# GpSimd gathers 96 of the 128 rows of one chunk per block, SyncE loads the other 32 one by one

## The chip, the core and the metric

The kernel runs on one core of a Trainium2 chip. The metric is the device time of one execution in microseconds. All times below are of the kernel as it stands before the change.

## What is computed

A graph with 6,250 nodes of 256 features and 200,000 edges, sorted by destination, goes through two graph convolutions, a linear attention beside them, and a mixture of eight experts. Only the convolutions matter for this change: each edge fetches the row of its source node, and the rows are summed at the destinations.

```python
def _gcn_conv(x, edge_index, edge_weight, W, b):
    ...
    norm = dis[row] * ew * dis[col]
    h = x @ W.T
    msg = h[row] * norm[:, None]
    out = jax.ops.segment_sum(msg, col, num_segments=n)
    return out + b
...
def _L0_gnn_ref(x, edge_index, edge_weight, ...):
    ...
    x = _block(x, edge_index, edge_weight, ln6_g, ln6_b, W6, b6)
    x = _block(x, edge_index, edge_weight, ln7_g, ln7_b, W7, b7)
    return x @ Wp.T + bp
...
    x = x + _L0_gnn_ref(...) + _L0_mix_ref(...)
    x = x + _L0_ffn_ref(...)
```

## The kernel before

**Blocks and chunks.** The 6,250 nodes make 49 blocks of 128 destinations (`W`), the edges 1,563 chunks of 128 (`NCH`), 32 chunks to a block (`CH`). A block multiplies its 32 chunks and two on each side (36 uses, `USES`, in groups of four): TensorE takes the 128 gathered rows of a chunk from a slot of `gs` (32 slots of 128x256 f32), multiplies them by a 128x128 matrix in `ss`, which VectorE writes (`scatter_group`), and adds the uses up in PSUM bank 0 (`messages`). Each use counts `main_used` up by one, and its end is what lets a slot be written again. The first use of a block is that of chunk -2, so chunk n is use n+2 (counted from 0).

**Two layers.** Layer 0 (`window1`, once for each block) runs the first convolution beside the attention, layer 1 (`window2`) the second one beside the experts and the gate. Both visit the 49 blocks in order; the middle ones are the body of a hardware loop on every engine. Some 240 us of preparation stand ahead, and a part between the layers (`over`) treats blocks with too many chunks.

**Who brings the rows.** GpSimd issues one indirect DMA for each chunk (`gathers`, L612): the numbers in one column of `src_row` name the 128 rows of the table `h1_d` (layer 0) or `h2_d` (layer 1) in HBM, and each gather waits on `main_used` until the slot is free. In layer 0 three chunks of each block (10 to 12, `STASH`) don't go that way: they were gathered from `x` ahead and stored in order, and SyncE loads them with one plain DMA (`stash_load`, L353). So GpSimd issues 29 gathers per block in layer 0 and 32 in layer 1.

**SyncE's program.** SyncE issues all plain DMAs, in the order in which they are written; a wait holds up all that stands behind it. Its loop of layer 0 (L442 to L466): the next piece of expert weights (L443), `hself` (L446), the low ids `slo` (L349), the store of `x1` (L452), `u2` (L453), `u1` (L457), the stash (L353, after the 15th use of the block), then, when `h2` is done, three stores (L461, L462, L465). Its loop of layer 1 (`block2`): `u2` (L505), the store of a finished block of the output from `u8` (L507, after `facc`, the count of the experts' sums), `hself` (L509, after the block's sum in PSUM was read, `acc_read`), `u1` (L511).

**What waits for the output's store.** `u8` is also the buffer into which VectorE adds the experts of the next block. VectorE's program of layer 1 has eight slots k in each `window2`; in slot 6 it stands at

```python
dve.wait_ge(s["out_stored"], 16 * (w + 1))                                    # L1485
dve.tensor_scalar(mask_c[:, :], mask_n[:, :], 1.0 / (H_UP * W_UP), ...)        # L1486
dve.tensor_tensor(u8[:, :], wide(4), u4[:, :], ALU.add).then_inc(s["facc"], 1) # L1488
```

The store of the same number w is the one that SyncE issues at L507 in the same block, after the sum of slot 5 (L1426). Behind that wait stand on VectorE `hidden_low` of slot 7 (L1432, which TensorE's `expert_out` waits for), the next block's matrices (L1281) and the read of bank 0 (L1501, `acc_read`), after which TensorE may start the next block.

Of the kernel before, what the change touches and what calls it, by code (L numbers as in the profile page):

```python
# [20 lines left out]
I32 = mybir.dt.int32  # L21
# [3 lines left out]
P = 128  # L25
N_NODES, N_EDGES, D = 6250, 200000, 256
KB = D // P
W = -(-N_NODES // P)
# [4 lines left out]
CH = 32  # L33
# [5 lines left out]
SLOTS = CH  # L39
S_SLOTS = 18  # L40
STASH, STASH_AT = 3, 10
STAGES, STAGE_SET, FIRST_STASH = 16, 4, 8
NSTASH = STASH * W
EARLY_STASH, LOW_IDS_AT = 16, 32
# [62 lines left out]
def gps_kernel(nc, x, src_cols, dst_cols, ew_cols, dst_rows, vecs, W6T, W7T, WpT, Wq, Wk, Wv, Wm, W1, W2,  # L107
               ln_cols, mix_cols, Wg, bg, eW, eb1, eb2, out):
    with ExitStack() as ctx:
# [20 lines left out]
        stash_d = nc.dram_tensor("stash_d", [NSTASH * P, D], F32).ap()  # L130
        slo_d = nc.dram_tensor("slo_d", [NSTASH, P], F32).ap()
        self2_d = nc.dram_tensor("self2_d", [(W + 2) * P, D], F32).ap()

        def rows(table, block):
            return table[bass.ds(block * P, P), :]
# [183 lines left out]
        def chunk_turn(layer, w, n):  # L319

            early = staged(n) if n < STAGES else 0
            if STASH_AT <= n < STASH_AT + STASH:
                return early + w
            return early + layer * (W if n < LAST_CH else W - 1) + w

        @block.sync
        def _(sp):
# [24 lines left out]
            def stash_load(w):  # L352
                sp.dma_start(gs[:, STASH_AT:STASH_AT + STASH, :],  # L353
                             stash_d[bass.ds(w * (STASH * P), STASH * P), :].rearrange("(j p) d -> p j d", p=P)
                             ).then_inc(s["stash_in"], 16)

            def h1_rows(table, t, n, done):
                sp.dma_start(table[(t + 1) * P:(t + n + 1) * P, :].rearrange("(t p) d -> p t d", p=P),  # L358
                             xh[:, t:t + n, :]).then_inc(done, 16)
# [27 lines left out]
            sp.dma_start(bgr[:, :], bg.to_broadcast([P, NE])).then_inc(s["later_in"], 16)  # L387
            sp.dma_start(eb1c[:, :, :], eb1).then_inc(s["later_in"], 16)
            sp.dma_start(eb2r[:, :], eb2).then_inc(s["later_in"], 16)
            sp.wait_ge(s["weights_set"], 3)  # L390
            sp.dma_start(slo_d[0:P, :], slo_rows[:, 0, :]).then_inc(s["blank_out"], 16)
            sp.dma_start(slo_d[P:NSTASH, :], slo_rows[0:NSTASH - P, 1, :]).then_inc(s["blank_out"], 16)
# [28 lines left out]
            def over(turn, table):  # L421

                n = over_count(sp)
                base = (turn - 1) * n
                with sp.Fori(0, n, 1) as t:
                    sp.wait_ge(s["over_links"], over_step(turn, n, t, OVER_BLOCK))
                    sp.sem_inc(s["gate"], 1)
                    r0 = sp.snap(sp.value_load(over_cell[0:1, CELL_BLOCK:CELL_BLOCK + 1], min_val=0, max_val=W) * P + P)
                    sp.dma_start(over_old[:, :], table[bass.ds(r0, P), :]).then_inc(s["over_old"], 16)
                    sp.wait_ge(s["over_links"], over_step(turn, n, t, OVER_SUM))  # L430
                    sp.dma_start(table[bass.ds(r0, P), :], over_new[:, :]).then_inc(s["over_out"], 16)
                    sp.wait_ge(s["over_out"], (base + t) * 16 + 16)
                    sp.sem_inc(s["gate"], 1)

            sp.wait_ge(s["self1_out"], 16 * (W // XG + 1))
            over(1, self1_d)
            sp.dma_start(hself[:, :], rows(self1_d, 1)).then_inc(s["self_in"], 16)
            def window1(w, first=False, last=False):
                before, here, after, piece = w * P - P, w * P, (w + 1) * P, w * EW_STEP
                if not isinstance(w, int):  # L440
                    before, here, after, piece = (sp.snap(v) for v in (before, here, after, piece))
                sp.wait_ge(s["ew_low"], w)  # L442
                sp.dma_start(ew_in[:, :], eW[:, bass.ds(piece, EW_STEP)]).then_inc(s["experts_in"], 16)  # L443
                if not first:
                    sp.wait_ge(s["acc_read"], w)
                    sp.dma_start(hself[:, :], self1_d[bass.ds(after, P), :]).then_inc(s["self_in"], 16)  # L446
                if not last:
                    sp.wait_ge(s["look_ps"], w + 1)
                    low_ids(w + 1 if isinstance(w, int) else sp.snap(w + 1))
                if not first:  # L450
                    sp.wait_ge(s["x1_done"], w)
                    sp.dma_start(x1_d[bass.ds(before, P), :], u5[:, :]).then_inc(s["x1_out"], 16)  # L452
                sp.dma_start(u2[:, :], x[bass.ds(here, P), :]).then_inc(s["other_in"], 16)  # L453
                if not last:
                    sp.wait_ge(s["xn1_tp"], w + 1)
                    sp.wait_ge(s["xn_kept"], w + 1)
                    sp.dma_start(u1[:, :], x[bass.ds(after, P), :]).then_inc(s["row_in"], 16)  # L457
                    sp.wait_ge(s["main_used"], w * USES + (STASH_AT + STASH + SIDE + S_SLOTS))
                    stash_load(w + 1 if isinstance(w, int) else sp.snap(w + 1))
                sp.wait_ge(s["h2_done"], w + 1)  # L460
                sp.dma_start(h2_d[bass.ds(here, P), :], u4[:, :]).then_inc(s["h2_out"], 16)  # L461
                sp.dma_start(self2_d[bass.ds(here, P), :], u4[:, :]).then_inc(s["h2_out"], 16)  # L462
                if not first:
                    sp.wait_ge(s["r_done"], w)
                    sp.dma_start(r_d[bass.ds(here, P), :], u6[:, :]).then_inc(s["r_out"], 16)  # L465
# [29 lines left out]
            def r_tile(w):  # L495
                sp.wait_ge(s["x3_done"], w)
                sp.dma_start(u2[:, :], rows(r_d, w)).then_inc(s["other_in"], 16)

            def block2(w, first=False):
                here, nxt, nxt2 = w * P, (w + 1) * P, (w + 2) * P  # L500
                if not isinstance(w, int):
                    here, nxt, nxt2 = (sp.snap(v) for v in (here, nxt, nxt2))
                if not first:
                    sp.wait_ge(s["x3_done"], w)
                    sp.dma_start(u2[:, :], r_d[bass.ds(here, P), :]).then_inc(s["other_in"], 16)  # L505
                sp.wait_ge(s["facc"], (NE + 1) * (w + 1))
                sp.dma_start(out[bass.ds(here, P), :], u8[:, :]).then_inc(s["out_stored"], 16)  # L507
                sp.wait_ge(s["acc_read"], W + w + 1)
                sp.dma_start(hself[:, :], self2_d[bass.ds(nxt2, P), :]).then_inc(s["self_in"], 16)  # L509
                sp.wait_ge(s["x2_done"], w + 2)  # L510
                sp.dma_start(u1[:, :], x1_d[bass.ds(nxt, P), :]).then_inc(s["row_in"], 16)  # L511

            block2(0, first=True)
            with sp.Fori(1, W) as w:
                block2(w)
            r_tile(W)
            out_tile(W)
            out_tile(W + 1)
# [6 lines left out]
        def _(pool):  # L525
# [75 lines left out]
            def gathers(layer, table):  # L601
                pool.wait_ge(s["table"], layer + 1)
                over(layer + 1, table)
                for c in range(NCH):
                    g, n = layer * W + c // CH, c % CH
                    if stashed(layer, n):
                        continue
                    if n >= CH - SIDE:
                        pool.wait_ge(s["main_used"], g * USES + (n - (CH - SIDE)) + 1 + S_SLOTS)
                    elif g:  # L610
                        pool.wait_ge(s["main_used"], (g - 1) * USES + n + SIDE + 1 + S_SLOTS)
                    pool.indirect_dma_start(  # L612
                        gs[:, n, :], None, table[:, :],
                        bass.IndirectOffsetOnAxis(ap=src_row[:, c:c + 1], axis=0),
                        element_offset=P * D).then_inc(s[f"main_in{n}"], 16)

            pool.wait_ge(s["tab_set"], OVER_TABLES)
# [902 lines left out]
        def _(pe):  # L1520
# [9 lines left out]
            def mm(out_ap, lhsT, rhs, first, last, **kw):  # L1530
                return pe.matmul(out_ap, lhsT, rhs, start=first, stop=last, **kw)  # L1531
# [141 lines left out]
            def messages(layer, w, k, uses=USES):  # L1673

                pe.wait_ge(s["main_set"], (layer * W + w) * USES + (k * U + U))
                for u in range(k * U, min(k * U + U, uses)):
                    ahead, n = divmod(u - SIDE, CH)
                    if stashed(layer, n):
                        pe.wait_ge(s["stash_set"], w + 1)
                    elif u >= SIDE:  # L1680
                        pe.wait_ge(s[f"main_in{n}"], (chunk_turn(layer, w, n) + (ahead + 1)) * 16)
                    m = mm(acc, ss[:, u % S_SLOTS, :], gs[:, n, :], u == 0, True, skip_group_check=True)
                    m.then_inc(s["main_used"], 1 if u + 1 < uses else USES - u)

# [248 lines left out]
```

## Time and profile before

| | us |
|---|---|
| three executions | 4044.83, 4049.66, 4049.95 (median 4049.66) |
| the profiled execution, its time | 4045.60 |
| its span, first to last instruction | 4043.9 |
| layer 0, from the first block to the last of 49 (L443 on SyncE) | 248.0 to 1984.2 |
| layer 1, from the first block to the last of 49 (L507 on SyncE) | 2065.5 to 3986.3 |

Busy time over the span: TensorE's matmuls 92%, VectorE 65%, GpSimd 74%, ScalarE 32%. SyncE computes nothing and isn't counted as busy; what it does is read from its DMA issues and its register instructions one by one. Busy shares are averages over stages with different limits, so the stages are looked at apart; a wait is read from what ended an engine's idle time, and an engine that is idle may still set the pace of another through the order of its queue.

### The profile page before, as it was taken

How to read it: one execution, taken by the hardware profiler on the slowest of the kernel's cores; microseconds unless marked ns; L12 is line 12 of the kernel's file. 1: busy time of each engine (PE TensorE's matmuls, PEld its weight loads, DVE VectorE, ACT ScalarE, POOL GpSimd, SP SyncE). 2: the span in 40 equal slices, each digit the busy share in tenths (PEclk: the TensorE clock that was granted, in tenths of full speed). 3: DMA queues.
4: the chain of work that ended last, by engine and by line, in shares of the span. 5: the costliest groups of instructions: out<-in, count | busy, mean ns of one | idle time of the engine just before them, and what ended most of it. 6: DMA issues, size and time to landing. Idle time of an engine off the chain costs nothing.

```text
span 4043.9 us, 90462 instructions
## 1 busy us (share of the span) xinstructions
PE 3713.7 (92%) x27277; PEld 3093.0 (76%) x27277; DVE 2620.4 (65%) x9622; ACT 1287.2 (32%) x3560; POOL 2995.9 (74%) x3162
## 2 busy tenths in 40 slices
PE   4968888899888998998899999999999999999999
PEld 3756766676666766676678888888888888888887
DVE  7847666666666666666756666666666666666664
ACT  3712222222222222222233333333333333333334
POOL 7767777777777777777677777777777777777773
PEclk9979998998899889889899999999999999999999
DMA  9775554455545555555443434444444444434442
GB/s 311 240 234 151 155 154 146 145 154 154 146 145 154 153 146 146 153 154 146 126 120 118 121 116 119 116 119 117 119 116 118 116 118 117 118 116 118 117 118 63
DMA packets 309764, 567.26 MB, mean 140 GB/s; under 512 B 65193, under 2 KB 208580, under 8 KB 309700
## 3 DMA queue, kind: packets, MB, share of 16 engines
q0 software_dynamic: 150144, 410.19, 35.8%
q1 hardware_dynamic: 159556, 156.37, 11.7%
q8 instruction: 21, 0.34, 0.0%
q14 instruction: 43, 0.35, 0.0%
HBM read 500.30 MB, written 66.00 MB: 140 GB/s over the span
## 4 chain that ended last, share of the span: by engine, by line
PE 72%; DMA 13%; DVE 5%; issue 4%; POOL 3%; SPq 1%; ACT 1%; DVEq 1%; POOLq 0%
PE bank L1531 70%; DMA gs<-h_d,src_row 12%; POOL gs L612 3%; PE bank L1564 2%; DVE ss L1281 2%; SPq L358 0%; SPq L334 0%; DVEq L1281 0%; DMA experts<-in_x 0%; DVE rstd L871 0%; DVE rstd L870 0%; DVE rstd L872 0%; SPq L346 0%; DVE st L879 0%; DMA self_d<-experts 0%
## 5 line engine op out<-in xcount | busy, mean ns | idle before, releaser
L612 POOL DMA_INDIRECT gs<-h_d,src_row x2979 | 2841.8, 954 | 907.5 <-issue 549.0
L1531 PE MATMUL bank<-gs,ss 128*128 128x256 f32 x7028 | 1866.0, 403 | 206.6 <-DMA gs<-h_d,src_row 157.7
L1531 PEld LDWEIGHTS bank<-gs,ss 128*128 128x128 f32 x7028 | 1280.2, 196 | 597.1 <-DMA gs<-h_d,src_row 313.8
L1281 DVE TENSOR_SCALAR ss<-iw,dst_all,ew_all 128x128 f32<-128x128 f32 x3514 | 978.6, 362 | 73.7 <-PE bank L1531 59.8
L851 ACT ACTIVATE bank<-bank,eb1c 128x128 f32<-128x128 f32 x1616 | 450.3, 341 | 696.7 <-PE bank L1531 684.5
L1531 PE MATMUL bank<-w,experts 128*128 128x128 f16 x9696 | 608.7, 219 | 0.0
L1531 PEld LDWEIGHTS bank<-w,experts 128*128 128x128 f16 x9696 | 572.7, 98 | 40.3 <-issue 16.6
L1531 PE MATMUL bank<-experts,w 128*128 128x256 f16 x4848 | 587.9, 273 | 6.7 <-DVE w L1432 6.3
L1432 DVE SCALAR_TENSOR_TENSOR w<-bank,w 128x512 f16<-128x512 f32 x404 | 278.4, 689 | 483.5 <-ACT w L854 483.5
L1531 PEld LDWEIGHTS bank<-experts,w 128*128 128x128 f16 x4848 | 459.2, 98 | 64.8 <-DVE w L1432 7.7
L1426 DVE SCALAR_TENSOR_TENSOR u<-bank,mask_c,u 128x256 f32<-128x256 f32 x404 | 193.1, 478 | 113.4 <-PE bank L1531 111.4
L854 ACT ACTIVATE w<-bank 128x512 f16<-128x512 f32 x404 | 241.3, 597 | 12.8
L767 ACT ACTIVATE u<-bank,dis 128x256 f32<-128x256 f32 x50 | 23.7, 474 | 533.4 <-PE bank L1531 533.4
L1564 PE MATMUL bank<-ident,u 128*128 128x128 f32 x626 | 113.6, 277 | 33.3 <-DVE over_new L1071 19.1
L1531 PE MATMUL bank<-w,zT 128*128 128x256 f32 x396 | 136.0, 479 | 0.9 <-ACT zT L736 0.5
L834 ACT COPY xT<-bank 128x256 f32<-128x256 f32 x50 | 18.6, 372 | 340.7 <-PE bank L1564 291.7
L1343 DVE TENSOR_SCALAR t_a<-bank 128x256 f32<-128x256 f32 x49 | 20.8, 425 | 162.6 <-PE bank L1531 162.6
L1249 DVE TENSOR_TENSOR prod<-bank,ohhi 128x441 f32<-128x441 f32 x49 | 30.3, 619 | 147.5 <-PE bank L1531 147.5
L1564 PEld LDWEIGHTS bank<-ident,u 128*128 128x128 f32 x626 | 82.3, 143 | 53.4 <-issue 27.4
L761 ACT ACTIVATE gs<-gs,vals 128x255 f32<-128x255 f32 x147 | 77.4, 589 | 135.6 <-DVE vals L1253 135.6
L1531 PEld LDWEIGHTS bank<-w,zT 128*128 128x128 f32 x396 | 98.7, 250 | 22.1 <-ACT zT L726 0.9
L870 DVE TENSOR_TENSOR rstd<-rstd 128x1 f32<-128x1 f32 x591 | 94.9, 161 | 22.9 <-DVE rstd L868 0.3
(318 smaller groups left out, 3363.1 us busy)
## 6 DMA issues: line engine op xcount, KB each, us to landing
gs<-h_d,src_row POOLq DMA_INDIRECT x2979
gs<-stash_d SPq DMA_DIRECT2D x49, 384.0 KB
hself<-self_d SPq DMA_DIRECT2D x99, 128.0 KB
u<-in_x SPq DMA_DIRECT2D x98, 128.0 KB
slo<-slo_d SPq DMA_DIRECT2D x49, 192.0 KB, 4.2
ew_in<-in_eW SPq DMA_DIRECT2D x49, 168.0 KB, 4.1
out<-u SPq DMA_DIRECT2D x51, 128.0 KB
h_d<-u SPq DMA_DIRECT2D x50, 128.0 KB
```

The source lines that it names most:

```text
L612: pool.indirect_dma_start(gs[:, n, :], None, table[:, :], bass.IndirectOffsetOnAxis(ap=src_row[:, c:c + 1], axis=0), element_offset=P * D) ...
L761: act.activation(row, row, ACT.Identity, scale=vals[:, j, 0:1], bias=vals[:, j, 1:2])
L767: act.activation(u4[:, :], wide(7), ACT.Copy, scale=dis[:, bass.ds(w, 1)]).then_inc(s["h2_done"], 1)
L851: act.activation(hid[e % 2][:, j, :], hid[e % 2][:, j, :], ACT.Gelu, scale=1.0 / (Z_UP * W_UP), bias=eb1c[:, e, j:j + 1]).then_inc(s["act_ ...
L854: act.activation(hT_part[e % 2][0][:, :, :], hid[e % 2], ACT.Copy, scale=H_UP).then_inc(s["h_high"], 1)
L870: ch.link(dve.tensor_tensor(t, y, y, ALU.mult))
L1249: dve.tensor_tensor(prod[:, :, :].rearrange("p (j a) w -> p j a w", j=STASH), found, ohhi[:, :, :].unsqueeze(2).to_broadcast([P, STASH, 3, ...
L1281: m = dve.tensor_scalar(ss[:, u % S_SLOTS, :], iw[:, :], dst_all[:, c], ew_all[:, c], ALU.is_equal, ALU.mult)
L1426: dve.scalar_tensor_tensor(out=u8[:, :], in0=wide((7, 5)[e % 2]), scalar=mask_c[:, e:e + 1], in1=u8[:, :], op0=ALU.mult, op1=ALU.add).then ...
L1432: dve.scalar_tensor_tensor(out=hT_part[e % 2][1][:, :, :], in0=hid[e % 2], scalar=H_UP, in1=hT_part[e % 2][0][:, :, :], op0=ALU.mult, op1= ...
L1531: return pe.matmul(out_ap, lhsT, rhs, start=first, stop=last, **kw)
L1564: m = pe.transpose(half(b)[:, k, :], src[:, k * P:(k + 1) * P], ident[:, :])
```

## The change

In each block but the first of a layer, chunk 13 (`TAIL_AT`) is brought in two parts: GpSimd's gather names its first 96 rows only, and SyncE loads rows 96 to 127. For that the 32 row numbers of that chunk of every block are copied once to a table in HBM (`src_tail`). In each block SyncE, once the slot is free (the 16th use of the block before), reads eight of the numbers into registers, checks each against its bounds, and issues a DMA of one 1 KB row for each, cut into 16 pieces of 64 bytes; four times over. TensorE waits for `tail_in` ahead of that chunk's use. In layer 0 this (`tail_rows`) stands behind `stash_load` and ahead of the three stores, in layer 1 behind the load of `u2` and ahead of the output's store. It runs 48 times in each layer.

```diff
+TAIL_AT, TAIL_ROWS, TAIL_STEP, SPREAD = STASH_AT + STASH, 32, 8, 16
...
+        src_tail = nc.dram_tensor("src_tail", [W, TAIL_ROWS], I32).ap()
...
+            def tail_rows(layer, table, w):
+
+                sp.wait_ge(s["main_used"], (layer * W + w - 1) * USES + (TAIL_AT + SIDE + 1 + S_SLOTS))
+                sp.sem_inc(s["gate"], 1)
+                for i in range(0, TAIL_ROWS, TAIL_STEP):
+                    _, found = nc.values_load_multi_w_load_instructions(
+                        src_tail[bass.ds(w, 1), i:i + TAIL_STEP], engines=[mybir.EngineType.SP], min_val=0, max_val=N_NODES - 1)
+                    for j, r in enumerate(found):
+                        row = P - TAIL_ROWS + i + j
+                        sp.dma_start(gs[row:row + 1, TAIL_AT, :].rearrange("p (a n) -> p a n", a=SPREAD),
+                                     table[bass.ds(r + P, 1), :].rearrange("p (a n) -> p a n", a=SPREAD)
+                                     ).then_inc(s["tail_in"], 16)
+
...
+                sp.dma_start(src_tail.rearrange("w i -> i w"),
+                             src_cols[P - TAIL_ROWS:P, :].rearrange("i (w c) -> i w c", c=CH)[:, :, TAIL_AT]
+                             ).then_inc(s["tail_in"], 16)
...
+            sp.wait_ge(s["tail_in"], 16)
             sp.dma_start(hself[:, :], rows(self1_d, 1)).then_inc(s["self_in"], 16)
...
                     stash_load(w + 1 if isinstance(w, int) else sp.snap(w + 1))
+                    tail_rows(0, h1_d, w + 1 if isinstance(w, int) else sp.snap(w + 1))
                 sp.wait_ge(s["h2_done"], w + 1)
...
-            def block2(w, first=False):
+            def block2(w, first=False, last=False):
...
                     sp.dma_start(u2[:, :], r_d[bass.ds(here, P), :]).then_inc(s["other_in"], 16)
+                if not last:
+                    tail_rows(1, h2_d, w + 1 if isinstance(w, int) else sp.snap(w + 1))
                 sp.wait_ge(s["facc"], (NE + 1) * (w + 1))
                 sp.dma_start(out[bass.ds(here, P), :], u8[:, :]).then_inc(s["out_stored"], 16)
...
+                    rows = P - TAIL_ROWS if n == TAIL_AT and g % W else P
                     pool.indirect_dma_start(
-                        gs[:, n, :], None, table[:, :],
-                        bass.IndirectOffsetOnAxis(ap=src_row[:, c:c + 1], axis=0),
+                        gs[0:rows, n, :], None, table[:, :],
+                        bass.IndirectOffsetOnAxis(ap=src_row[0:rows, c:c + 1], axis=0),
...
+                    if n == TAIL_AT and (not isinstance(w, int) or w):
+                        pe.wait_ge(s["tail_in"], (layer * (W - 1) + w) * (16 * TAIL_ROWS) + 16)
                     m = mm(acc, ss[:, u % S_SLOTS, :], gs[:, n, :], u == 0, True, skip_group_check=True)
```

What this makes of SyncE's program can be read in the order of its instructions (a name before the arrow is what is written, behind it what is read; ISA is a register instruction; xN counts equal ones in a row). First the loop of layer 1, from its branch on, before the change:

```order
L514 UNCONDITIONAL_BRANCH
L505 ISA [waits x3_done]
L505 DMA u<-r_d 128x256
L506 ISA
L507 DMA out<-u 128x256 [waits facc]
L508 REGISTER_ALU
L509 ISA [waits acc_read]
L509 DMA hself<-self_d 128x256
L511 ISA [waits x2_done]
L511 DMA u<-x_d 128x256
L514 REGISTER_ALU
L514 COMPARE_AND_BRANCH
```

and the same loop's start with the change (its lines are numbered as in the changed file: L526 is L505 of before):

```order
L537 UNCONDITIONAL_BRANCH
L526 ISA [waits x3_done]
L526 DMA u<-r_d 128x256
L361 ISA
L364 TENSOR_LOAD src_tail_ptr [waits main_used]
L364 ISA
L364 REGISTER_ALU
L364 TENSOR_LOAD src_tail
L364 ISA x16
L368 ISA
L368 DMA gs<-h_d 1x256
L368 ISA
```

Four such pieces stand there: each loads the table's address from HBM (`src_tail_ptr`), adds the block's place to it, loads eight numbers, checks them with 16 instructions and issues eight rows with two each (ISA, DMA). The output's store (now L530) comes after the 32nd row:

```order
L368 ISA
L368 DMA gs<-h_d 1x256
L368 ISA
L368 DMA gs<-h_d 1x256
L529 REGISTER_ALU
L530 DMA out<-u 128x256 [waits facc]
L531 REGISTER_ALU
L532 ISA [waits acc_read]
L532 DMA hself<-self_d 128x256
```

The second place is SyncE's loop of layer 0, where the last of the 32 rows now stands between the stash and the stores (L482, L483, L486 are L461, L462, L465 of before):

```order
L368 DMA gs<-h_d 1x256
L368 ISA
L368 DMA gs<-h_d 1x256
L482 DMA h_d<-u 128x256 [waits h2_done]
L483 DMA self_d<-u 128x256
L486 DMA r_d<-u 128x256 [waits r_done]
L489 REGISTER_ALU
L489 COMPARE_AND_BRANCH
```

Ahead of the change the same stores followed the stash directly:

```order
L457 DMA u<-in_x 128x256 [waits xn_kept,xn1_tp]
L458 ISA
L353 ISA [waits main_used]
L353 DMA gs<-stash_d 128x3x256
L461 DMA h_d<-u 128x256 [waits h2_done]
L462 DMA self_d<-u 128x256
L465 DMA r_d<-u 128x256 [waits r_done]
```

In both loops all of SyncE's later DMAs of the block have moved behind the 32 rows; no other engine's instructions changed their order.

## Rows read from the trace of the kernel before

**Rows 1.** Two stages (0, 1): length, PE PEld DVE ACT POOL busy, PEclk, DMA, GB/s.
```profile
247.00:1984.00 1737.00, 1543.73 (x7246) 1190.04 (x7245) 1174.32 (x4806) 406.33 (x1054) 1317.70 (x1377) 0.90 0.51 150
2040.00:3985.00 1945.00, 1930.21 (x18215) 1710.78 (x18216) 1215.11 (x4035) 730.34 (x2140) 1472.99 (x1550) 1.00 0.41 118
```

**Rows 2.** The view of waits, GpSimd's gathers: us in total, times, longest.
```profile
POOL gs L612 <- issue: 549.0, 1802, 0.3
...
POOL gs L612 <- PE bank L1531: 358.5, 1177, 0.3
```

**Rows 3.** The gather's line: ns min/median/max, first and last start in us.
```profile
L612 POOL DMA_INDIRECT gs<-h_d,src_row x2979: 942/946/1682, 217.8 to 3987.6; - x199
```

**Rows 4.** The output's store in layer 1 (columns as in rows 3).
```profile
L507 SPq DMA_DIRECT2D out<-u x49: 343/355/362, 2065.5 to 3986.3; - x49
```

**Rows 5.** The same store of one block, in SyncE's timeline: start, us, line.
```profile
2861.55 0.35 SPq L507 DMA_DIRECT2D out<-u  x1
```

**Rows 6.** TensorE's timeline, the same block of layer 1: start, us, matmuls.
```profile
2837.10 1.99 PE L1531 MATMUL bank<-gs,ss 128*128 128x256 f32 x8
...
2850.43 1.89 PE L1531 MATMUL bank<-gs,ss 128*128 128x256 f32 x8
...
2874.36 2.78 PE L1531 MATMUL bank<-experts,w 128*128 128x256 f16 x24
2876.98 1.34 PE L1531 MATMUL bank<-gs,ss 128*128 128x256 f32 x5
```

**Rows 7.** VectorE's timeline, the same block: slot 5's sum, then slots 6 and 7.
```profile
2861.05 0.47 DVE L1426 SCALAR_TENSOR_TENSOR u<-bank,mask_c,u 128x256 f32<-128x256 f32 x1
...
2866.92 0.17 DVE L1486 TENSOR_SCALAR mask_c<-mask_n 128x8 f32<-128x8 f32 x1 [0.28 <-PE bank L1531]
...
2867.46 0.48 DVE L1426 SCALAR_TENSOR_TENSOR u<-bank,mask_c,u 128x256 f32<-128x256 f32 x1
2870.04 0.69 DVE L1432 SCALAR_TENSOR_TENSOR w<-bank,w 128x512 f16<-128x512 f32 x1 [2.10 <-ACT w L854]
```

**Rows 8.** SyncE's loads of a register and their check (columns as in rows 3).
```profile
L428 SPq TENSOR_LOAD <-over_cell x2: 269/272/274, 241.3 to 2025.7; - x2
L428 SPq FUSED_REGOPS  x2: 164/164/164, 241.6 to 2026.0; - x2
L428 SPq SEQ_ASSERT  x2: 18/18/18, 241.8 to 2026.3; - x2
...
L304 SPq TENSOR_LOAD <-over_cell x2: 282/374/466, 240.1 to 2024.8; - x2
```

**Rows 9.** SyncE's issue of one load, and one addition of registers (same columns).
```profile
L453 SPq DMA_DIRECT2D u<-in_x x49: 332/333/733, 248.9 to 1994.1; - x49
...
L430 SPq ALU_OP  x2: 37/42/48, 242.5 to 2026.9; - x2
```

**Rows 10.** The store of L431 (128x256, SBUF to HBM), from issue to landing.
```profile
DMA to landing us min/median/max: 1.8/2.2/2.5
```

**Rows 11.** SyncE's timeline in a block of layer 0: its first and last stretch.
```profile
1029.76 0.36 SPq L461 DMA_DIRECT2D h_d<-u  x1
...
1032.72 0.33 SPq L349 DMA_DIRECT2D slo<-slo_d  x1
1039.90 0.36 SPq L452 DMA_DIRECT2D x_d<-u  x1
1040.44 0.33 SPq L453 DMA_DIRECT2D u<-in_x  x1
...
1041.59 0.38 SPq L353 DMA_DIRECT2D gs<-stash_d  x1
```

**Rows 12.** Between the layers: TensorE's timeline (idle in brackets), then that stretch (columns of rows 1).
```profile
2040.43 0.66 PE L1564 MATMUL bank<-ident,u 128*128 128x128 f32 x2 [6.81 <-DVE u L1413]
...
2038.80:2045.70 6.90, 5.27 (x31) 4.61 (x32) 3.13 (x13) 2.09 (x6) 5.07 (x7) 0.51 0.43 123
```

**Rows 13.** The queue of SyncE's DMAs, from the page: packets, MB, share of 16 engines.
```profile
q1 hardware_dynamic: 159556, 156.37, 11.7%
```

More of the change, by code:

```diff
@@ L389, in _ @@
             sp.dma_start(eb2r[:, :], eb2).then_inc(s["later_in"], 16)
+            with nc.allow_non_contiguous_dma(reason="one chunk of each block"):
+                sp.dma_start(src_tail.rearrange("w i -> i w"),
+                             src_cols[P - TAIL_ROWS:P, :].rearrange("i (w c) -> i w c", c=CH)[:, :, TAIL_AT]
+                             ).then_inc(s["tail_in"], 16)
             sp.wait_ge(s["weights_set"], 3)
@@ L513, in _ @@
             block2(0, first=True)
-            with sp.Fori(1, W) as w:
+            with sp.Fori(1, W - 1) as w:
                 block2(w)
+            block2(W - 1, last=True)
             r_tile(W)
```

## The prediction

> **What bounds the kernel now.** First I split the span by stage [rows 1]: layer 0 takes 1737 us for 48 blocks, 36.2 us each, and layer 1, counted by its output stores [rows 4], (3986.3 - 2065.5) / 48 = 40.0 us each. Then I look for the engine that never rests. TensorE's matmuls fill 1543.73 of 1737 us in layer 0 and 1930.21 of 1945 in layer 1, but the view of waits shows GpSimd idle for at most 0.3 us ahead of any gather, whether "issue" or TensorE is named as releaser [rows 2]: with 0.946 us for a gather [rows 3] it issues one every 1.25 us, so 29 take 36.2 us and 32 take 39.9 us. GpSimd sets the pace of both layers; in layer 1 TensorE has nearly no room behind it. SyncE, the engine that gets the new work, has long waits, so the question is what is queued behind that work, and when it is needed.
>
> For this I lay one block of layer 1 side by side. TensorE starts it at 2837.10 and ends its 16th use at 2850.43 + 1.89 = 2852.32 [rows 6]; only then may SyncE begin the 32 rows. VectorE ends slot 5's sum at 2861.52 and SyncE stores the output at 2861.55 [rows 5, 7]. At 2866.92 VectorE runs L1486, which stands behind the wait on that very store [rows 7]. A store of this size lands 2.2 us after its issue [rows 10]. So between the 16th use and the last moment at which the output's store may be issued without harm there are 2866.92 - 2852.32 - 2.3 = **12.3 us**.
>
> **The change part by part.**
>
> *GpSimd.* 96 of 2,979 gathers name 96 rows in place of 128. If the time goes by rows, each saves a quarter of 0.946 us, 0.24 us; if it is fixed, nothing. That is 0 to 23 us over both layers, as long as GpSimd sets the pace. By what follows it no longer does, and I take 0.
>
> *SyncE, 32 rows of a block.* A row is a register instruction, a move and a DMA. From L452's issue at 1039.90 (0.36 us) to L453's at 1040.44 lie 0.18 us of such instructions and gaps [rows 11], the issue of L453 itself takes 0.333 us [rows 9]: 0.52 us per row. That was measured with 128 rows to the DMA; one row in 16 pieces could be a little cheaper, which I leave aside. A check is 0.164 + 0.018 us and two gaps of some 0.04 us that the starts show, 0.26 us [rows 8]. No row shows a register load from HBM, or of eight words. A single word from SBUF takes 0.272 us in SyncE's loop and up to 0.466 us outside it [rows 8]. I take 0.272 for the first word and, less an instruction's own 0.042 us [rows 9], 0.23 for each further one: 0.50 us for the two words of the address and 1.88 for the eight numbers, 2.46 us with two gaps. Their address costs two register instructions, 0.18 us as above. A quarter of the work is 8 x 0.52 + 8 x 0.26 + 2.46 + 0.18 = 8.88 us, the whole **35.5 us per block**. If a load brings all its words in one trip (0.272 us and a gap, twice), a quarter is 7.04 and the whole 28.2 us; at 0.466 us for each of ten words it is 11.16 and 44.6 us. I keep these as the ends.
>
> The Trainium skill (Runtime: NRT & Kernel Launch, section Instruction fetch mechanics) puts a register load at about 200 ns per register even in bulk. By that the work would be an estimated 34.0 us per block and the whole time 5125 us; no row here shows such a load.
>
> *Layer 1.* 35.5 us don't fit into 12.3. The output's store is late, VectorE stands at L1485, and with it all that is behind: the matrices of the next block, slot 7's `hidden_low`, `acc_read`. TensorE runs out of work soon after. A block then goes round a new loop: its start to the 16th use, 15.2 us [rows 6]; the 32 rows, 35.5; SyncE's store and its landing, 2.3 [rows 10]; then from L1486 to the next block's start. That last stretch took 2876.98 - 2866.92 = 10.1 us, but TensorE did other work in it which is now done during the wait. What remains is 1.0 us to the end of L1426, 0.69 for L1432 [rows 7], 2.78 for the two experts' matmuls [rows 6] and some 0.5 for the hand-overs: 5.0 us. Last, TensorE now idles about 17 us per block. After 6.81 us of idling between the layers it started at 2040.43 and was at 0.51 of its clock (1.2 GHz) until 2045.70 [rows 12]: 5.3 us at half speed lose 2.6. Sum: 15.2 + 35.5 + 2.3 + 5.0 + 2.6 = 60.6 us against 40.0, +20.6 us in 48 blocks, **+989 us**.
>
> *Layer 0.* Behind the 32 rows stand three stores, the expert weights, `hself` and `slo`. SyncE's own work in a block is two stretches, 1029.76 to 1033.05 and 1039.90 to 1041.97, 3.3 + 2.1 us [rows 11], 5.6 with the register instructions ahead of each. 35.5 + 5.6 = 41.1 us don't fit into 36.2, and SyncE becomes the pace: +4.9 us in 48 blocks, **+236 us**. Up to 30.6 us the rows would cost nothing here. That `slo`, `hself` and the weights come later costs nothing more as long as SyncE's queue is the pace; if one is late for ScalarE, some us per block come on top, which the range takes in.
>
> *The rest.* 96 x 32 x 16 = 49,152 small packets join a queue whose packets took 11.7% of 16 x 4044 us / 159,556, 47 ns each [rows 13]: 145 us on each engine over the whole run, beside a DMA share of 0.51 and 0.41 [rows 1]. They are hidden, since the rows are issued far more slowly than that. Copying the numbers once is 1,568 packets at most, 5 us beside the preparation's other transfers: 0. TensorE's one more wait per block is passed by the time it comes, except in layer 0, where it is the wait on SyncE already counted.
>
> **The sum.** The profiled execution took 4045.6 us, 4.1 less than the median of the three: 4045.6 + 989 + 236 = 5271, so **5270 us**.
>
> **The rivals.**
>
> *The loads are one trip each.* 28.2 us per block: layer 0 stays at 36.2 us, layer 1 comes to 53.3: 4045.6 + 48 x 13.3 = 4684 us. For it: a load is one instruction. Against it: nothing in the trace has more than one word.
>
> *Each word is dear.* 44.6 us: layer 0 at 50.2, layer 1 at 69.7 us, together 6144 us. For it: HBM is farther than the SBUF that the rows show.
>
> *Only SyncE's queue counts.* If VectorE's wait were met from an earlier store, layer 1 would stay GpSimd's, and only layer 0's 236 us would be left: 4282 us. Against it: the store has the number of the wait, and lands 3 us ahead of it today.
>
> *The rows hide, and the kernel is faster.* If SyncE's work ended within 12.3 us, that is 0.38 us for a row with all that belongs to it, both layers would follow GpSimd and gain 0.24 us in 96 blocks: 4023 us. Against it: the issue alone takes 0.333 us. The Trainium skill (DMA: Bandwidth & Descriptors, section Issuing engines are not separate DMA queues) holds that issuing from several engines saves only the sequencer's time to issue, usually small beside the DMA. By that rule this rival would win; here the issue of a 1 KB row is as dear as one of 128 KB, and the rows speak against it.
>
> **How the numbers follow.** My forecast, rows of 31 to 41 us per block, gets 0.62, the cheap loads 0.16, the dear ones 0.17, layer 0 alone 0.03, the faster kernel 0.02. The range goes from 30.5 us per block (55.6 us in layer 1, layer 0 unchanged: 4045.6 + 749 = 4795, with some catching up 4780) to 42.5 us (layer 0 +11.9, layer 1 +27.6: 5942, say 5950); what it leaves out are most of the cheap and about half of the dear loads and the two small cases. Faster or slower by over 0.2%, about 8 us, is what a measurement of this kernel can tell from no change: faster 0.02, same 0.01, slower 0.97.
>
> **What would show it.** In the profile after, TensorE's idle time in layer 1 should be some 17 us per block, VectorE's longest wait should be the one ahead of L1486, ended by the output's DMA, and the time from a block's first row DMA to its last should be some 33 us on SyncE. GpSimd's gathers should wait for TensorE by far more than 0.3 us. Layer 1 should be near 2900 us, layer 0 near 1970. I would be wrong if VectorE passed L1486 without a wait, if the register loads were below 0.62 us or above 4.7 us per quarter, or if a row took far less than 0.5 us on SyncE.

## The result and the profile after

| | us |
|---|---|
| before, median of four executions | 4049.37 (4044.83 to 4049.95) |
| with the change, median of four executions | 4849.24 (4844.66 to 4850.85) |
| ratio, with its 95% interval | 1.197 (1.196 to 1.199) |
| the profiled execution, its time and its span | 4848.8 and 4847.1 |
| forecast, with its range | 5270 (4780 to 5950) |

The change costs 800 us. The direction and the two places were forecast; the size was half too large, 1225 us of extra time where 803 came (4848.8 - 4045.6, one profiled execution against the other). The time lies in the forecast's range, near its lower end, and nearer to the rival of cheap loads (4684) than to 5270. In the changed file the lines have moved: L507 (the output's store) is L530, L1486 is L1511, L1426 is L1451, L1432 is L1457, L612 is L637, L461 is L482, and TensorE's L1531 is L1556. The rows are issued at L368, their numbers loaded and checked at L364.

I read the page first: the chain that ended last, which before the change went through TensorE for 72% of the span and through SyncE for 1%, now goes through SyncE for 55% (its shares by engine, then by line).

```profile
SPq 55%; PE 23%; issue 17%; DMA 2%; DVE 2%; ACT 1%; DVEq 0%; POOLq 0%
SPq L364 30%; PE bank L1556 22%; SPq L368 20%; DMA out<-u 2%; DVE w L1457 1%; PE bank L1589 0%; SPq L355 0%; SPq L336 0%; SPq L466 0%; SPq L472 0%; SPq L486 0%; SPq L463 0%; SPq L483 0%; SPq L482 0%; SPq L351 0%
```

On this chain, loading and checking the numbers (L364) is 30% of the span and issuing the rows (L368) another 20%. The view of waits (us in total, times, longest) tells who pays.

```profile
POOL gs L637 <- PE bank L1556: 1052.5, 1055, 16.0
...
DVE mask_c L1511 <- DMA out<-u: 932.9, 48, 20.0
...
PE bank L1556 <- DVE w L1457: 651.5, 54, 14.1
...
PE bank L1556 <- DMA gs<-h_d: 346.2, 48, 8.8
```

GpSimd, which before never waited over 0.3 us [rows 2], now waits up to 16 us for TensorE to free a slot. VectorE waits at L1511 in all 48 blocks of layer 1, 19.4 us on average, for the store of the output. TensorE waits for VectorE in layer 1 and, 7.2 us in each of 48 blocks, for the rows themselves in layer 0. The two stages follow, with the columns of [rows 1]. The first stretch ends where SyncE begins its last rows of layer 0, the second runs from its first rows of layer 1 to its last ones. So what compares with [rows 1] is the period of a block given below, and not these lengths.

```profile
247.00:2068.00 1821.00, 1406.86 (x7176) 1232.07 (x7176) 1155.10 (x4754) 410.12 (x1041) 1320.42 (x1380) 0.90 0.49 143
2164.00:4745.00 2581.00, 1948.98 (x17828) 1706.27 (x17826) 1176.05 (x3932) 714.09 (x2094) 1463.11 (x1537) 0.88 0.30 88
```

From SyncE's first load of one block to that of the next, a block takes 38.5 us in layer 0 (36.2 before) and 54.5 us in layer 1 (40.0 before): 48 x 2.3 + 48 x 14.5 = 806 us, against the 803 measured. Layer 1 has seven eighths of it.

In the blocks of layer 0 SyncE has no wait left. Its timeline, from the stores of one block to those of the next, is full (start, us, line):

```profile
1057.34 0.38 SPq L482 DMA_DIRECT2D h_d<-u  x1
...
1062.67 0.38 SPq L355 DMA_DIRECT2D gs<-stash_d  x1
1068.39 27.02 SPq L368 DMA_DIRECT2D gs<-h_d  x32
1095.50 0.38 SPq L482 DMA_DIRECT2D h_d<-u  x1
```

From the first store to the stash's end are 5.7 us of its own work, 6.0 with the gaps; the 5.3 us from there to the first row are loads and checks of the first eight numbers, and the rest are rows.

One block of layer 1 shows the loop. SyncE (start, us, line; the 32 rows stand as one group):

```profile
3256.10 27.05 SPq L368 DMA_DIRECT2D gs<-h_d  x32
3283.35 0.38 SPq L530 DMA_DIRECT2D out<-u  x1
3290.81 0.37 SPq L532 DMA_DIRECT2D hself<-self_d  x1
```

VectorE, in the brackets its idle time:

```profile
3285.12 0.17 DVE L1511 TENSOR_SCALAR mask_c<-mask_n 128x8 f32<-128x8 f32 x1 [19.50 <-DMA out<-u]
```

TensorE, from its last work ahead of the wait to the 16th use of the next block:

```profile
3269.68 3.67 PE L1556 MATMUL bank<-gs,ss 128*128 128x256 f32 x16
3286.86 4.34 PE L1556 MATMUL bank<-experts,w 128*128 128x256 f16 x24 [13.51 <-DVE w L1457]
3291.04 1.89 PE L1556 MATMUL bank<-gs,ss 128*128 128x256 f32 x8
...
3304.02 1.89 PE L1556 MATMUL bank<-gs,ss 128*128 128x256 f32 x8
```

The last row goes out at 3283.15, the store of the output 0.2 us behind it, VectorE goes on at 3285.12, TensorE at 3286.86 after 13.51 idle us, the next block starts at 3291.04, and its 16th use ends at 3304.02 + 1.89 = 3305.91, from where SyncE may load the next numbers. In sum 14.9 (start to 16th use) + 31.8 (the rows' work) + 1.9 (store and landing) + 5.9 (L1511 to the next block) = 54.5 us.

What SyncE does for a row is seen by line: ns min/median/max, first and last start.

```profile
L364 SPq TENSOR_LOAD <-src_tail x384: 1037/1088/2179, 256.7 to 4750.8; - x192
L364 SPq TENSOR_LOAD <-src_tail_ptr x376: 986/1132/3026, 290.0 to 4749.6; - x188
L364 SPq FUSED_REGOPS  x3448: 37/147/166, 258.9 to 4753.8; - x192
L364 SPq SEQ_ASSERT  x3072: 18/18/23, 259.1 to 4754.0; - x192
...
L368 SPq FUSED_REGOPS  x3072: 46/46/56, 260.9 to 4757.0; - x192
L368 SPq DMA_DIRECT2D gs<-h_d x3072: 224/225/322, 261.1 to 4757.1; - x192
```

The load of eight numbers takes as long as that of the two words of an address, 1.09 and 1.13 us. A row takes 0.417 us from one issue to the next, 0.225 of it the DMA's issue, its check 0.25 us. A block's work is then 8 loads x 1.1 + 32 x 0.25 + 32 x 0.417 = 8.8 + 8.0 + 13.3 = 30.1 us; with the gaps and the address 32.5 us are measured in layer 0 and 31.8 in layer 1 (medians, first load's start to last row's end). The other side of the trade is GpSimd's line:

```profile
L637 POOL DMA_INDIRECT gs<-h_d,src_row x2979: 911/946/1287, 218.1 to 4747.0; - x199
```

The median is that of the 128-row gathers; those of 96 rows take 0.915 us, 0.03 us less.

### The profile page after: what moved, and what is told of

It reads as the page before. It is cut to its first block, busy times and chain, and to the rows that moved or that the text cites. A ratio compares the mean times of both kernels' runs of the same rounds, so it can differ in the third digit from the quotient of the medians.

```text
span 4847.1 us, 107609 instructions
## 1 busy us (share of the span) xinstructions
PE 3656.8 (75%) x27277; PEld 3184.4 (66%) x27277; DVE 2604.9 (54%) x9622; ACT 1297.0 (27%) x3560; POOL 2995.6 (62%) x3162
## 3 DMA queue, kind: packets, MB, share of 16 engines
q1 hardware_dynamic: 167284, 159.54, 10.4%
## 4 chain that ended last, share of the span: by engine, by line
SPq 55%; PE 23%; issue 17%; DMA 2%; DVE 2%; ACT 1%; DVEq 0%; POOLq 0%
SPq L364 30%; PE bank L1556 22%; SPq L368 20%; DMA out<-u 2%; DVE w L1457 1%; PE bank L1589 0%; SPq L355 0%; SPq L336 0%; SPq L466 0%; SPq L472 0%; SPq L486 0%; SPq L463 0%; SPq L483 0%; SPq L482 0%; SPq L351 0%
## 5 line engine op out<-in xcount | busy, mean ns | idle before, releaser
L637 POOL DMA_INDIRECT gs<-h_d,src_row x2979 | 2842.9, 954 | 1638.7 <-PE bank L1556 1052.5
L1556 PE MATMUL bank<-gs,ss 128*128 128x256 f32 x7028 | 1684.3, 386 | 377.7 <-DMA gs<-h_d 346.2
L1556 PEld LDWEIGHTS bank<-gs,ss 128*128 128x128 f32 x7028 | 1298.7, 193 | 567.4 <-DMA gs<-h_d 358.9
L1556 PE MATMUL bank<-experts,w 128*128 128x256 f16 x4848 | 660.6, 294 | 651.5 <-DVE w L1457 651.5
L1556 PEld LDWEIGHTS bank<-experts,w 128*128 128x128 f16 x4848 | 491.8, 105 | 755.9 <-DVE u L1451 655.1
L1306 DVE TENSOR_SCALAR ss<-iw,dst_all,ew_all 128x128 f32<-128x128 f32 x3514 | 979.0, 354 | 14.9 <-DVE iw L1311 6.5
L1556 PE MATMUL bank<-w,experts 128*128 128x128 f16 x9696 | 608.7, 219 | 0.0
L1556 PEld LDWEIGHTS bank<-w,experts 128*128 128x128 f16 x9696 | 572.7, 98 | 40.4 <-issue 16.6
L1511 DVE TENSOR_SCALAR mask_c<-mask_n 128x8 f32<-128x8 f32 x50 | 8.7, 174 | 934.1 <-DMA out<-u 932.9
L1457 DVE SCALAR_TENSOR_TENSOR w<-bank,w 128x512 f16<-128x512 f32 x404 | 277.6, 687 | 390.1 <-ACT w L879 390.1
L1451 DVE SCALAR_TENSOR_TENSOR u<-bank,mask_c,u 128x256 f32<-128x256 f32 x404 | 192.8, 477 | 52.9 <-PE bank L1556 50.9
L1384 DVE SCALAR_TENSOR_TENSOR experts<-ew_in,experts 128x336 f32 (+1 forms) x49 | 24.9, 509 | 362.0 <-ACT experts L817 362.0
L817 ACT ACTIVATE experts<-ew_in 128x336 f32 (+1 forms) x49 | 23.6, 483 | 602.2 <-DMA ew_in<-in_eW 602.2
L1556 PEld LDWEIGHTS bank<-nT,w 128*128 128x128 f32 x784 | 172.8, 323 | 9.5 <-ACT nT L803 0.9
L1556 PE MATMUL bank<-nT,w 128*128 128x128 f32 x784 | 169.4, 406 | 0.5 <-ACT nT L803 0.5
```

The source lines that it names most:

```text
L637: pool.indirect_dma_start(gs[0:rows, n, :], None, table[:, :], bass.IndirectOffsetOnAxis(ap=src_row[0:rows, c:c + 1], axis=0), element_off ...
L1306: m = dve.tensor_scalar(ss[:, u % S_SLOTS, :], iw[:, :], dst_all[:, c], ew_all[:, c], ALU.is_equal, ALU.mult)
L1451: dve.scalar_tensor_tensor(out=u8[:, :], in0=wide((7, 5)[e % 2]), scalar=mask_c[:, e:e + 1], in1=u8[:, :], op0=ALU.mult, op1=ALU.add).then ...
L1457: dve.scalar_tensor_tensor(out=hT_part[e % 2][1][:, :, :], in0=hid[e % 2], scalar=H_UP, in1=hT_part[e % 2][0][:, :, :], op0=ALU.mult, op1= ...
```

## The experiments

The theory that went into them (A in the expectations) names T, SyncE's time for a block's rows: a block of layer 0 takes the larger of 36.2 us and T + 6.0, one of layer 1 the larger of 40.0 us and T + 22.7, since T stands in one loop with the output's store. The main rival (B) is a cost per row, wherever the row stands. Further questions were what a load costs (by the trip or by the word), and whether GpSimd saves anything. In the table T is the median of a run's blocks and the block their mean period; where the store stands between the rows, T holds it too. In the run with layer 1 only, layer 0's period is that of the loads of expert weights (247.9 to 1987.8 us, 48 blocks).

| run | time us | before us | ratio (95%) | T us | block, layer 0 / 1, us |
|---|---|---|---|---|---|
| layer 0 only | 4149.76 | 4048.00 | 1.025 (1.022 to 1.028) | 32.5 / none | 38.4 / 40.0 |
| layer 1 only | 4748.25 | 4048.00 | 1.173 (1.170 to 1.177) | none / 31.5 | 36.2 / 54.6 |
| 24 rows | 4415.91 | 4048.00 | 1.091 (1.088 to 1.094) | 24.6 / 23.7 | 36.3 / 47.7 |
| 16 rows | 4054.72 | 4054.96 | 1.000 (0.999 to 1.001) | 16.7 / 15.8 | 36.4 / 40.1 |
| no checks | 4415.01 | 4048.59 | 1.091 (1.089 to 1.093) | 24.5 / 23.4 | 36.2 / 47.6 |
| 16 numbers a load | 4590.81 | 4054.96 | 1.132 (1.130 to 1.134) | 29.5 / 28.3 | 36.2 / 51.3 |
| store ahead | 4149.49 | 4048.00 | 1.025 (1.022 to 1.028) | 32.5 / 33.5 | 38.5 / 40.0 |
| store ahead, 16 numbers a load | 4052.27 | 4054.96 | 0.999 (0.998 to 1.000) | 29.5 / 31.7 | 36.3 / 40.1 |
| gather of 96 alone | 4053.11 | 4054.96 | 1.000 (0.999 to 1.001) | none | |
| gather of 32 alone | 4046.78 | 4048.59 | 1.000 (0.999 to 1.001) | none | |

**One layer at a time.** Layer 0 only: SyncE's rows, the shorter gather and TensorE's wait are left to layer 0.

```diff
-                if not last:
-                    tail_rows(1, h2_d, w + 1 if isinstance(w, int) else sp.snap(w + 1))
...
-                    rows = P - TAIL_ROWS if n == TAIL_AT and g % W else P
+                    rows = P - TAIL_ROWS if n == TAIL_AT and g % W and not layer else P
```

> Only layer 0 has the 32 rows on SyncE; layer 1 gathers all 128. Theory A (SyncE's time in its queue: a block of layer 0 takes the larger of 36.2 us and the rows' 32.5 plus 6.0 us of SyncE's other work, a block of layer 1 the larger of 40.0 and the rows' 31.8 plus 22.7 us of the round through the output's store): 48 x 2.3 = 112 us more than before, near 4160 us. Rival B (each row costs by its traffic and its wait, wherever it stands, so both layers pay the same): half of the 800 us, near 4450 us.

Layer 1 only is the mirror of it: the call in `window1` is taken out.

```diff
                     stash_load(w + 1 if isinstance(w, int) else sp.snap(w + 1))
-                    tail_rows(0, h1_d, w + 1 if isinstance(w, int) else sp.snap(w + 1))
```

> Only layer 1 has the 32 rows on SyncE. A: 48 x 14.5 = 695 us more than before, near 4745 us, with a block of layer 1 at 54.5 us and one of layer 0 at 36.2. B: near 4450 us.

102 and 700 us, together the 800 of the whole change. The same 48 x 32 rows cost seven times as much in layer 1 as in layer 0, so no price per row describes them, and B falls. With layer 1 alone, its wait is as long as with both:

```profile
DVE mask_c L1510 <- DMA out<-u: 921.9, 48, 20.2
```

**Fewer rows.** `TAIL_ROWS` is 24, then 16, in place of 32.

```diff
-TAIL_AT, TAIL_ROWS, TAIL_STEP, SPREAD = STASH_AT + STASH, 32, 8, 16
+TAIL_AT, TAIL_ROWS, TAIL_STEP, SPREAD = STASH_AT + STASH, 24, 8, 16
```

> 24 rows on SyncE, 104 on GpSimd. A: the rows take 24 us, layer 0 is back at 36.2 us per block, layer 1 at 23.9 + 22.7 = 46.6: 48 x 6.6 = 317 us, near 4365 us. B: three quarters of 800 us, near 4650 us.

> 16 rows on SyncE, 112 on GpSimd. A: the rows take 16 us, so 16 + 22.7 = 38.7 us is below layer 1's 40.0 and layer 0 is far from its limit: no difference from before, within 10 us of 4049. B: half of 800 us, near 4450 us.

16 rows cost nothing, 24 rows 368 us: the cost has a threshold, as A has and B has not. For 16 rows VectorE still waits for the store, 4.0 us in each block, and GpSimd keeps its pace all the same:

```profile
POOL gs L637 <- issue: 554.7, 1819, 0.3
...
POOL gs L637 <- PE bank L1556: 353.6, 1160, 0.3
...
DVE mask_c L1511 <- DMA out<-u: 191.4, 48, 4.8
```

So a wait of VectorE at L1511 isn't yet a loss. By the loop it becomes one where 22.7 us + T passes 40.0 us, at T = 17.3 us; that point is an estimate from the changed kernel's 22.7, and the runs show no loss at T = 15.8 and one at 23.4. The 24 rows took 50 us more than A said, 1.0 us per block: their loop was 47.7, T + 24.0 and not T + 22.7. A block of that run shows most of it (VectorE, then TensorE):

```profile
3227.09 0.17 DVE L1511 TENSOR_SCALAR mask_c<-mask_n 128x8 f32<-128x8 f32 x1 [11.84 <-DMA out<-u]
```

```profile
3228.84 5.30 PE L1556 MATMUL bank<-experts,w 128*128 128x256 f16 x24 [5.84 <-DVE w L1457]
3233.93 1.95 PE L1556 MATMUL bank<-gs,ss 128*128 128x256 f32 x8
```

The stretch from L1511 to the next block is 6.8 us in place of 5.9. These 0.9 of the 1.3 us lie in the experts' matmuls, 5.30 us in place of 4.34, and most blocks of either run read like these; the rest is tenths in the store and in the stretch to the 16th use. The granted clock over them is 0.50 here (1.2 GHz throughout) and 0.62 in the changed kernel, though TensorE idled longer there.

**Without the checks.** The numbers are used as they are loaded; the register instructions of the check go.

```diff
-                        src_tail[bass.ds(w, 1), i:i + TAIL_STEP], engines=[mybir.EngineType.SP], min_val=0, max_val=N_NODES - 1)
+                        src_tail[bass.ds(w, 1), i:i + TAIL_STEP], engines=[mybir.EngineType.SP], min_val=0, max_val=N_NODES - 1,
+                        skip_runtime_bounds_check_because="the numbers are an input's, all below N_NODES")
```

> The bounds check of each row number is left out. If the checks' 0.25 us each lie in SyncE's own time, as the row sums of the changed kernel say, a block's rows take 32 x 0.25 = 8 us less, about 24 us: layer 0 is back at 36.2 us a block, layer 1 at 24 + 22.7 to 24 = 46.7 to 48 us a block, and the kernel near 4370 to 4420 us. If the checks lie beside other work (DMAs going out), the time stays near 4849 us.

The 8 us leave T (23.4 in layer 1, from 31.8), and the time falls to 4415 us: within 1 us of the kernel with 24 rows and its checks, whose T is 23.7. Two unlike edits with nearly the same T give the same time. SyncE's register instructions count as fully as its DMAs.

**Sixteen numbers a load.** `TAIL_STEP` is 16: two loads of numbers and two of the address in a block, in place of four and four.

```diff
-TAIL_AT, TAIL_ROWS, TAIL_STEP, SPREAD = STASH_AT + STASH, 32, 8, 16
+TAIL_AT, TAIL_ROWS, TAIL_STEP, SPREAD = STASH_AT + STASH, 32, 16, 16
```

> The numbers are read sixteen at a time in place of eight; all else as in the changed kernel. If a register load costs one trip to HBM whatever its words (A: 1.1 us each, two loads and their address instructions less, twice: 5.0 us): the rows take 27 us, layer 0 is back at 36.2, layer 1 at 26.8 + 22.7 = 49.5 us, near 4505 us. If it goes by words (the step of the prediction; then sixteen take 2.2 us and only the address loads are saved): 29.2 us of rows, layer 1 at 51.9, near 4620 us.

Between both: neither one trip of 1.1 us nor a price for each word.

```profile
L364 SPq TENSOR_LOAD <-src_tail x192: 1831/1996/2777, 257.3 to 4484.8; - x192
```

Two words take 1.13 us, eight 1.09, sixteen 2.00. With that T is 28.3 in layer 1, and T + 22.7 = 51.0 against 51.3 measured; in layer 0 T + 6.0 = 35.5 fits below 36.2, which is what its blocks take.

**The store ahead of most rows.** In layer 1 SyncE issues eight rows, then the output's store, then the other 24. For that the load of `u2` had to leave the place ahead of the rows: each block now loads the next block's, so `r_tile(W)` at the end goes too.

```diff
-                if not first:
-                    sp.wait_ge(s["x3_done"], w)
-                    sp.dma_start(u2[:, :], r_d[bass.ds(here, P), :]).then_inc(s["other_in"], 16)
+                sp.wait_ge(s["x3_done"], w + 1)
+                sp.dma_start(u2[:, :], r_d[bass.ds(nxt, P), :]).then_inc(s["other_in"], 16)
                 if not last:
-                    tail_rows(1, h2_d, w + 1 if isinstance(w, int) else sp.snap(w + 1))
+                    tail_rows(1, h2_d, w + 1 if isinstance(w, int) else sp.snap(w + 1), ((0, 8),))
                 sp.wait_ge(s["facc"], (NE + 1) * (w + 1))
                 sp.dma_start(out[bass.ds(here, P), :], u8[:, :]).then_inc(s["out_stored"], 16)
+                if not last:
+                    tail_rows(1, h2_d, w + 1 if isinstance(w, int) else sp.snap(w + 1), ((8, 8), (16, 8), (24, 8)), wait=False)
```

> Layer 1 of SyncE in another order: u2 is loaded one block earlier, only the first 8 rows stand ahead of the output's store, the other 24 behind it; the same rows, loads and traffic. A: the store is in time again, SyncE's 32 us of rows and some 3 us of other work fit into 40, so layer 1 takes 40 us per block and only layer 0's 112 us are left: near 4160 us, and VectorE's wait at the mask is gone. B: still near 4850 us.

The 700 us of layer 1 are gone, with all rows and checks still in it: the time is that of layer 0 alone (4149.5 and 4149.8 us). SyncE's timeline has the order, and the view of waits no longer names the store at VectorE's line (now L1512):

```profile
2999.94 3.23 SPq L369 DMA_DIRECT2D gs<-h_d  x8
3004.45 0.38 SPq L530 DMA_DIRECT2D out<-u  x1
3009.57 19.06 SPq L369 DMA_DIRECT2D gs<-h_d  x24
```

```profile
DVE mask_c L1512 <- PE bank L1557: 14.0, 49, 1.2
```

So what cost 14.5 us per block was the place of the store behind the rows, and not their work on SyncE. `u2`'s load had to move along and wasn't moved alone; but it was the store, and not that load, that VectorE waited for.

**Both mends.** The store ahead, and 16 numbers a load where 16 rows stand together; that brings layer 0 below its 36.2 us, as in the run with 16 numbers a load.

> Both mends together: SyncE's new order in layer 1 and, where it can, sixteen numbers at a time (layer 0: twice sixteen; layer 1: eight ahead of the store, then eight and sixteen). A: the rows take 27 us in layer 0, 33 with SyncE's other work, below 36.2, and fit into layer 1: within 10 us of before, a ratio of 0.997 to 1.002, since GpSimd's gathers save 3 us at most. B: near 4850 us. If the gathers' time went by rows it would be 23 us faster than before.

All 32 rows by SyncE are now free in both layers, and GpSimd paces again:

```profile
POOL gs L638 <- PE bank L1557: 361.6, 1186, 0.3
```

Yet the time is that of before, 0.999 (0.998 to 1.000): there was nothing to win.

**What GpSimd saves.** Without SyncE's rows and TensorE's wait for them, its gather names 96 rows, then 32. The other rows of that chunk are left out of the sums, so both runs tell the time of GpSimd's part and no more.

```diff
-                    rows = P - TAIL_ROWS if n == TAIL_AT and g % W else P
+                    rows = 32 if n == TAIL_AT and g % W else P
```

> GpSimd's part alone: its gather of that chunk names 96 rows, nobody loads the other 32 (the slot keeps what it held, so rows 96 to 127 of that chunk are left out of the sums). A (a gather's time is nearly fixed: in the changed kernel the 96-row gathers take 0.916 us and the others 0.946): 96 x 0.03 = 3 us less than before, ratio 0.999 to 1.000. Rival (time by rows, the 0.24 us of the prediction's upper bound): 23 us less, ratio 0.9943.

> GpSimd names only 32 of the 128 rows of that one chunk per block, and nobody loads the other 96, which are left out of the sums. If a gather's time is nearly fixed (0.946 us for 128 rows, 0.916 for 96, so about 0.03 us per 32 rows): 96 gathers less 0.09 us each, 9 us less than before, near 4040 us. If it goes by rows (three quarters of 0.946 us saved): 96 x 0.71 = 68 us less, near 3981 us.

Both take the time of before. By rows the second one would have had to gain 1.7%; its interval ends at 0.14%. Of the 9 us that A gave it, 2 were measured (up to 6 by the interval). GpSimd's timeline in the run with 32 rows shows a part of the rest: the third of these gathers is the short one.

```profile
1000.58 0.95 POOL L634 DMA_INDIRECT gs<-h_d,src_row  x1 [0.30 <-issue]
1001.83 0.95 POOL L634 DMA_INDIRECT gs<-h_d,src_row  x1 [0.30 <-PE bank L1553]
1003.08 0.87 POOL L634 DMA_INDIRECT gs<-h_d,src_row  x1 [0.30 <-issue]
1004.26 0.96 POOL L634 DMA_INDIRECT gs<-h_d,src_row  x1 [0.30 <-PE bank L1553]
```

A gather of 128 rows takes 0.946 us, of 96 rows 0.915, of 32 rows 0.870 (medians); the 0.30 us behind it stay, and the gather after a short one takes 0.012 to 0.016 us more. That leaves some 0.06 us per short gather of 32 rows, about 6 us in all; whether the 4 us from there to the 2 measured are noise, the interval doesn't tell. A quarter of the rows costs 92% of the time, so taking rows off a gather gains next to nothing. A whole gather less would take an estimated 1.25 us (0.946 + 0.30) off GpSimd's block; no run tried it.

## Why the prediction held in direction and missed in size

*What bounds before, and that the rows don't fit: right.* GpSimd's gathers paced both layers, and with 32 rows SyncE's queue set the period of both. In layer 1 TensorE stood close behind GpSimd, with some 15 us of room in 1945 [rows 1], so a faster gather could have won little there in any case. The rivals in which the rows hide or only layer 0 pays (4023 and 4282 us) fell with the first profile.

*The place in layer 1: right, and shown.* Forecast was a wait at L1486 (now L1511) ended by the output's DMA, one loop through rows, store, VectorE and TensorE. The wait is there, 932.9 us of it, and putting the store ahead of most rows takes it away. What of the step was wrong is the threshold. The 12.3 us of room [rows 6, 7] are the point from which VectorE waits; with 16 rows, T = 15.8, it waits 4.0 us per block, near the 3.5 that this gives, without a loss. The loss begins at some 17.3 us, by the loop that the prediction itself added up: L1486 to the next block was taken at 5.0 us there and not at 10.1, as TensorE does its other work meanwhile.

*SyncE's 35.5 us per block: too much, the term that missed most.* Measured were 32.5 and 31.8. The row was put at 0.52 us from a DMA of 128 rows with an issue of 0.333 us [rows 9, 11]; it took 0.417 with an issue of 0.225, and 32 x 0.10 = 3.3 us is nearly all of the difference. "A little cheaper, which I leave aside" should have gone into the sum, and the premise that a 1 KB row is as dear to issue as 128 KB was wrong. The check, 0.26 us, was 0.25. From the first row's issue to the last's end are 27.05 us; the "some 33" of the prediction doesn't follow from its own terms either, which give 35.5 less the first loads, their address and eight checks, 30.8. The measured 32 us lie near the lower end of the forecast's 31 to 41. So the time came out nearer to the rival of cheap loads, though the loads were not cheap.

*The loads: the sum near by luck, the reason wrong.* 2.46 us for a quarter were reckoned as ten words at 0.23 to 0.27 us; 1.09 + 1.13 = 2.22 came, as two loads whose time does not depend on two words or eight. A trip priced too low and words priced one by one offset each other. The rival of one trip had the form right up to eight words and the trip four times too cheap, at 0.272 us, from a word in SBUF. The Trainium skill (Runtime: NRT & Kernel Launch, section The ~15µs preamble/postamble breakdown) has a register load of some 1.3 us as one trip to HBM for a few words. The trace agrees for two and eight words, with 1.13 and 1.09 us, and no longer for sixteen, with 2.00. By the 200 ns per register of the Trainium skill (Runtime: NRT & Kernel Launch, section Instruction fetch mechanics) two registers would take an estimated 0.4 us, eight 1.6 and sixteen 3.2, which the trace doesn't bear out.

*The rest of layer 1's loop: 60.6 us forecast, 54.5 measured.* Of the 6.1 us too many, 3.7 are SyncE's, 0.4 the store (2.3 forecast, 1.9 measured, its landing 1.7), 0.3 the start to the 16th use, and 1.7 the stretch from L1511 on, with the half clock: 5.0 + 2.6 forecast, 5.9 measured. The experts' matmuls took 4.34 us in place of 2.78, so the half clock cost 1.6 us and not 2.6. TensorE's idling was 13.5 us, not some 17, in keeping with the shorter rows.

*Layer 0: 41.1 us forecast, 38.5 measured.* SyncE's own work is 6.0 us per block (forecast 5.6), the rows 32.5 in place of 35.5. Where the missing time went is thus 48 x (6.1 + 2.6) = 418 us of the 422 between the forecast's 1225 and the 803 measured.

*GpSimd's gain, taken as 0: right.* It was taken as 0 because SyncE would set the pace; the runs add that it is next to nothing without SyncE's rows too. The gather of 96 alone came to 0.9996 (0.9987 to 1.0005), so it gains 0.13% at most, and the 0.24 us per gather of the upper bound was 0.03.

*The small packets: wrong, without effect.* Forecast were 49,152; SyncE's queue grew from 159,556 [rows 13] to 167,284, by 7,728. Of these 1,584 are there without any row (161,140 in the run with the gather of 96 alone), which leaves two for a row, one of 1 KB and one under 512 bytes: a contiguous row of 1 KB was not sent in the 16 pieces that the code writes.

*The rival in which the rows hide, and its rule.* The Trainium skill (DMA: Bandwidth & Descriptors, section Issuing engines are not separate DMA queues) has the issue as usually small beside the DMA. For a single DMA this trace doesn't speak against it: a row's issue with its register instructions is 0.417 us, and the 128 KB store lands 1.7 us after its issue. What the rival left out is that 32 such issues, 13.3 us, and the loads and checks between them stand in one queue ahead of the store.

*What stays open.* Why the clock stays at its lower level longer after the shorter idle time of the 24-row kernel isn't known; the run with 16 numbers a load, with 10.44 us idle and 4.19 us for the same matmuls, lies with the changed kernel. Whether a row issued without its 16 pieces is cheaper still wasn't tried.

## What to carry to other kernels

Before work is put on an engine that seems idle, look at what stands behind it in that engine's queue and who waits for it: the same rows cost 102 us in one layer, 700 in the other, and nothing in that other layer once the one store that VectorE waited for stood ahead of most of them. First measure what the relieved engine's instruction costs at a smaller size, since here three quarters fewer rows saved 8% of a gather. A wait is not yet a loss, as the 16 rows show; add up the loop that it stands in and compare it with the pace.

## What the runs showed of the hardware that was not expected

- SyncE's load of registers from HBM took 1.13 us for two words, 1.09 us for eight and 2.00 us for sixteen.
- An indirect gather of 1 KB rows took 0.946 us on GpSimd for 128 rows, 0.915 for 96 and 0.870 for 32, with 0.30 us behind each.
- SyncE's issue of a DMA of one 1 KB row took 0.225 us, that of 128 rows 0.333 us [rows 9].
- After 13.51 idle us TensorE was granted 0.62 of its clock over the next 4.18 us, after 5.84 idle us in the kernel with 24 rows 0.50 over 5.09 us:

```profile
3286.86:3291.04 4.18, 4.17 (x25) 3.15 (x25) 3.19 (x10) 0.00 (x0) 0.00 (x0) 0.62 0.00 0
```

```profile
3228.84:3233.93 5.09, 5.09 (x24) 3.66 (x25) 4.09 (x13) 0.00 (x0) 0.00 (x0) 0.50 0.02 6
```
